# Five groups of constant products taken out of TensorE's queue in an eight-layer graph and expert network

## The chip, the cores and the metric

The kernel runs on one core of one Trainium2 chip. The metric is the device time of one execution in microseconds (us); what is compared is the median of several runs.

## The reference

A residual stream `x` of 625 nodes by 256 channels in float32 goes through eight layers. Each normalises `x` over its channels without scale or shift, computes a result from it, and adds it:

```
x = x + L0_gnn(layernorm(x), edges)      x = x + L0_ffn(layernorm(x))
x = x + L1_gnn(layernorm(x), edges)      x = x + L1_ffn(layernorm(x))
x = x + L2_gnn(layernorm(x), edges)      x = x + L2_ffn(layernorm(x))
x = x + L3_gnn(layernorm(x), edges)      x = x + L3_ffn(layernorm(x))
```

The change touches three of them. `L2_gnn` is two graph convolutions (`x @ W`, degree-normalised sum over the edges, batch norm, relu: 256 to 128 to 64 channels) and a last linear layer over the input and both results. `L2_ffn` is a mixture of 16 experts: gate logits `x @ gate_w`, the best two experts of each node, for each `relu(x @ w1 + b1) @ w2 + b2`, a weighted sum, and a layer norm. `L3_ffn` is slice attention with 8 heads: softmax over 64 slices for each node and head, slice tokens as weighted sums, attention among the 64 tokens of each head, tokens spread back over the nodes, an output product.

## The kernel before

The 625 nodes are five tiles (`NT`) of 125 rows (`TP`); `x`, the normalised `xn` and its transpose `xnT` stay in on-chip memory. The stages run one after the other, each in a block with one instruction stream for each engine, written by hand, with semaphores between them. An engine's queue is in order: an instruction that waits holds all behind it. A stage's first instruction on an engine comes after the stage before has ended on the engines.

Every stage starts alike. VectorE aggregates the statistics (`norm_vector`, line 193), GpSimd makes `rstd` (`norm_pool`, lines 202 and 203), VectorE writes the five tiles of `xn` (line 196), and TensorE turns each into two transposes as it comes (`norm_tensor`, line 212). ScalarE copies the transposes out as `xnT` in three instructions (`norm_scalar`, lines 218 and 220): the first two need eight of the ten transposes. Then TensorE multiplies with `xnT`.

What follows in the stages that the change touches:

- `l2_gnn`: twenty records of `xnT` by `w1` (line 1604); five products that spread the inverse root degrees over the partitions (line 1612), which need `diag` from VectorE (line 1567); ScalarE's copies of both (lines 1545 and 1550); then the product with the adjacency (line 1640), 313 and 312 columns.
- `l2_ffn`: the router (`gate_tensor`, line 1353: 16 columns for each tile), then VectorE's choice of two experts, rank and tables, and with these the fetches of the expert blocks.
- `l3_ffn`: logits for each tile (line 2307, two products of 512 columns, and line 2309, a one-row product for the bias); VectorE and ScalarE make the softmax; sums over the nodes (lines 2315 and 2317); the small products of the tokens; the turned softmax (line 2348); the turned attention (line 2355, needs `at`, line 2292); lines 2361, 2366 and 2372 up to the output.

A float32 product appears in the profile as two records, a transpose as one. `keep_clock(nc, m, n, bank)` issues `n` products of the identity with a ramp of 512 columns, all constants, into a bank of PSUM; nobody reads the result, and the products wait for no semaphore and signal none. It stands in five places: with 3 products ahead of `norm_tensor` in `l2_gnn`, `l2_ffn` and `l3_ffn` (lines 1597, 1943, 2300), with 2 ahead of the wait for `diag` in `l2_gnn` (line 1608), with 1 ahead of the wait for `at` in `l3_ffn` (line 2352). The stage `l1_ffn` (lines 1314 to 1366) starts with `norm_tensor` and has none; its first products are those of line 1318.

Of the kernel before, what the change touches and what calls it, by code (L numbers as in the profile page):

```python
# [987 lines left out]
    return ins  # L988


def keep_clock(nc, m, n, bank=7):


    for _ in range(n):
        nc.tensor.matmul(m.ps[:, bank, :], m.ident[:, :], m.iota[:, 0:512], start=True, stop=True, skip_group_check=True)  # L995


def mark(nc, m):


    return nc.tensor.matmul(m.ps[0:1, 7, 511:512], m.zeros[:, 0:1], m.zeros[:, 0:1], start=True, stop=True,  # L1001
                            skip_group_check=True)
# [487 lines left out]
def l2_gnn(nc, m, A):  # L1490
    D1, D2 = 128, 64
    with ExitStack() as ctx:
# [23 lines left out]
        def h_place(t, d):  # L1516
            return (6, t * d) if t < 4 else (7, 0)

        def fc_place(t):
            return 3 + t // 2, (t % 2) * C  # L1520

        @block.sync
        def _(sp):
            sp.dma_start(W[:, 0:1344], A["w_l2g"]).then_inc(s("w"), 16)
            sp.dma_start(b2[:, 0:3], A["l2g_small"]).then_inc(s("w"), 16)
# [68 lines left out]

        @block.tensor
        def _(pe):
            keep_clock(nc, m, 3)
            norm_tensor(nc, m, pe, st)
            pe.wait_ge(s("xnT_done"), XNT)
            pe.wait_ge(s("w"), 32)  # L1600
            for t in range(NT):
                b, c = h_place(t, D1)
                for k in range(KC):
                    ins = nc.tensor.matmul(m.ps[0:TP, b, c:c + D1], m.xnT[:, k, t * TP:(t + 1) * TP], w1[:, k, :],
                                           start=k == 0, stop=k == KC - 1)
                if t >= 3:
                    ins.then_inc(s("h_made0"), 1)
            keep_clock(nc, m, 2, bank=0)
            pe.wait_ge(s("diag"), NT)
            for t in range(NT):  # L1610
                b, c = (1, t * TP) if t < 4 else (2, 0)
                ins = nc.tensor.matmul(m.ps[:, b, c:c + TP], m.ones[0:TP, :], diag[:, t, :], start=True, stop=True)
                if t >= 3:
                    ins.then_inc(s("dinvT_made"), 1)

            def fc(*parts):

                for t in range(NT):
                    b, c = fc_place(t)
                    for lhsT, rhs in parts:  # L1620
                        if lhsT is not None:
                            lhsT = lhsT[:, t * TP:(t + 1) * TP]
                        nc.tensor.matmul(m.ps[0:TP, b, c:c + C], m.ones[0:1, 0:TP] if lhsT is None else lhsT, rhs,
                                         start=False, stop=False, skip_group_check=True)

            pe.wait_ge(s("adj"), NT)
            for n, (d, h) in enumerate(((D1, h1), (D2, h2))):
                if n == 1:
                    pe.wait_ge(s("xT"), 1)
                    for t in range(NT):  # L1630
                        b, c = h_place(t, D2)
                        ins = nc.tensor.matmul(m.ps[0:TP, b, c:c + D2], xT[0][:, t * TP:(t + 1) * TP], w2[:, :], start=True,
                                               stop=True)
                        if t >= 3:
                            ins.then_inc(s("h_made1"), 1)
                pe.wait_ge(s(f"h{n}"), NT)
                pe.wait_ge(s("dinvT"), 2)
                for i, (a, b) in enumerate(HALF):
                    for t in range(NT):
                        ins = nc.tensor.matmul(m.ps[0:d, 1 + i, 0:b - a], h[:, t, :], adj[:, t, a:b], start=t == 0,  # L1640
                                               stop=t == NT - 1)
                    ins.then_inc(s(f"o_made{n}"), 1)

                if n == 0:
                    for b in range(3, 6):
                        nc.tensor.matmul(m.ps[0:TP, b, :], m.zeros[:, 0:TP], m.zeros[:, :], start=True, stop=False,
                                         skip_group_check=True)
                    fc((None, m.row("L2_gnn_bfc", 1)), (m.xnT[:, 0, :], wfc[:, 0, :]), (m.xnT[:, 1, :], wfc[:, 1, :]))
                else:
                    fc((xT[0], wfc[:, 2, :]))  # L1650
            pe.wait_ge(s("xT"), 2)
            fc((xT[1][0:D2, :], wfc[0:D2, 3, :]))
            for b in range(3, 6):
                nc.tensor.matmul(m.ps[0:TP, b, :], m.zeros[:, 0:TP], m.zeros[:, :], start=False, stop=True,
                                 skip_group_check=True).then_inc(s("fc_made"), 1)


def l2_ffn(nc, m, A, slices):
# [5 lines left out]
    with ExitStack() as ctx:  # L1664
# [275 lines left out]
        @block.tensor  # L1940
        def _(pe):
            st.credit(pe, *[f"{n}{h}" for n in ("x_turned", "h_made0", "h_made1", "y_made") for h in range(2)])
            keep_clock(nc, m, 3)
            norm_tensor(nc, m, pe, st)
            gate_tensor(nc, m, pe, s, wr, NE)

            pe.wait_ge(s("lower"), 1)
            pe.wait_ge(s("chosen"), 1)
            for t in range(NT):
                for u in range(t + 1):  # L1950
                    nc.tensor.matmul(m.ps[0:TP, 6, t * NE:(t + 1) * NE], (lower if u == t else all16)[:, :], chosen[:, u, :],
                                     start=u == 0, stop=u == t)
            for u in range(NT):
                ins = nc.tensor.matmul(m.ps[0:TP, 7, 0:NE], all16[:, :], chosen[:, u, :], start=u == 0, stop=u == NT - 1)
            ins.then_inc(s("ranked"), 1)
            pe.wait_ge(s("slots"), 2)
            for v in range(2 * NT):
                ins = nc.tensor.matmul(m.ps[:, 3, 0:NB + 1], seat[:, v, :], which[:, v, :], start=v == 0, stop=v == 2 * NT - 1)
            ins.then_inc(s("who_made"), 1)

            def turn(i, h, more):

                pe.wait_ge(s(f"xb{h}"), i * 16 + 16 * more)
                for k in range(KC):
                    ins = nc.tensor.transpose(m.ps[:, h, k * P:(k + 1) * P], xb[h][:, k * P:(k + 1) * P], m.ident[:, :])  # L1965
                ins.then_inc(s(f"x_turned{h}"), 1)

            turn(0, 0, 1)

            def block_work(i, h, e):  # L1970
                pe.wait_ge(s(f"w0{h}"), (i + 1) * 16)
                pe.wait_ge(s(f"xT{h}"), i + 1)
                pe.wait_ge(s(f"hT{h}"), i * 4 + 1)
                for c in range(4):
                    for k in range(KC):
                        ins = nc.tensor.matmul(m.ps[:, 2 + c // 2 * 2 + h, (c % 2) * P:(c % 2 + 1) * P],  # L1976
                                               w1[h][:, (k * 4 + c) * P:(k * 4 + c + 1) * P], xT[h][:, k, :],
                                               start=k == 0, stop=k == KC - 1)
                    if c % 2:
                        ins.then_inc(s(f"h_made{c // 2}{h}"), 1)  # L1980
                turn(i, 1 - h, h + 1)
                pe.wait_ge(s(f"w1{h}"), (i + 1) * 16)
                pe.wait_ge(s(f"y_taken{h}"), i + 1)
                for c in range(4):
                    pe.wait_ge(s(f"hT{h}"), i * 4 + (c + 2))
                    ins = nc.tensor.matmul(m.ps[:, 6 + h, 0:C], hT[h][:, c, :], w2[h][:, c * C:(c + 1) * C],  # L1986
                                           start=c == 0, stop=c == 3)
                ins.then_inc(s(f"y_made{h}"), 1)

            for_blocks(pe, block_work)  # L1990
            pe.wait_ge(s("blocks_over"), 1)
            gate_turn(nc, m, pe, s, gate, gateT, NE, b2)
            pe.wait_ge(s("acc"), NT)
            slices.products(nc, m, pe)
# [193 lines left out]
def l3_ffn(nc, m, A, slices):  # L2188
    NH, D, G = 8, 64, 64
    SCALE = D ** -0.5  # L2190
    with ExitStack() as ctx:
# [105 lines left out]

        @block.tensor
        def _(pe):
            keep_clock(nc, m, 3)  # L2300
            norm_tensor(nc, m, pe, st)
            pe.wait_ge(s("xnT_done"), XNT)
            pe.wait_ge(slices.sem("wc"), 3)
            for t in range(NT):
                b = (3, 4, 5, 6, 7)[t]
                for k in range(KC):
                    nc.tensor.matmul(m.ps[0:TP, b, :], m.xnT[:, k, t * TP:(t + 1) * TP], wc[:, k, :, :].rearrange("p h g -> p (h g)"),  # L2307
                                     start=k == 0, stop=False)
                nc.tensor.matmul(m.ps[0:TP, b, :], m.ones[0:1, 0:TP], bc[:, :, :].rearrange("p h g -> p (h g)"), start=False,  # L2309
                                 stop=True).then_inc(s("logits"), 1)  # L2310
# [14 lines left out]
            for h in range(NH):  # L2325
                o = m.ps[0:D, 5, h * G:(h + 1) * G]
                for k in range(KC):
                    nc.tensor.matmul(o, wfx[:, k, h * D:(h + 1) * D], zT[:, k, h * G:(h + 1) * G], start=k == 0, stop=False)  # L2328
                ins = nc.tensor.matmul(o, m.row("L3_ffn_b_fx", 1)[:, h * D:(h + 1) * D], norm[0:1, h * G:(h + 1) * G], start=False,  # L2329
                                       stop=True)  # L2330
# [12 lines left out]
            for j in range(NH // 2):  # L2343
                for t in range(NT):
# [4 lines left out]
                                              m.ident[0:TP, 0:TP])  # L2349
                    if t >= 3:  # L2350
                        ins.then_inc(s("sw_turned"), 1)
            keep_clock(nc, m, 1, bank=0)
            pe.wait_ge(s("at"), 1)
            for h in range(NH):
                ins = nc.tensor.transpose(m.ps[0:G, 0, h * G:(h + 1) * G], at[:, h, :], m.ident[0:G, 0:G])
# [145 lines left out]
```

## Time and profile before

| | us |
|---|---|
| median of 3 runs | 918.96 (917.11 to 932.89) |
| the profiled execution | 917.52 |
| its span, first to last instruction | 915.7 |
| mean granted clock of TensorE over the span | 0.838 of full speed |
| TensorE busy with products | 725.0 (79%) |
| VectorE, ScalarE, GpSimd busy | 427.5, 197.4, 275.6 |

The page gives the span, the busy time of each engine, and the span in 40 equal slices (22.9 us each) with the granted clock of TensorE in tenths. The timeline gives instructions in order of time, merged where one line repeats. The page says of products that their ends are modelled and that they are pipelined: a group's time over its count is the spacing, which is shorter than the mean duration of one.

### The profile page before, as it was taken

What the parts mean: (1) busy time and instruction counts of PE and PEld (TensorE: products, weight loads), DVE (VectorE), ACT (ScalarE), POOL (GpSimd) and SP (SyncE); (2) the same over time, 40 slices, a digit from 0 to 9 for tenths busy, and PEclk for the clock granted to TensorE, in tenths of its full rate; (3) what the DMA queues carried; (4) which work ended last, traced back from release to release, by engine and by line L of the source; (5) the groups of instructions that cost most, each with busy time, mean ns of one, the idle gap of its engine ahead of it and who ended that gap; (6) DMA issues with size and microseconds to landing.
All of it is one profiled execution on the core that took longest, in us unless ns stands there. A gap on an engine that the chain in (4) does not pass through costs nothing. (4 is left out here: it accounts for less than half of the span.)

```text
span 915.7 us, 11725 instructions
## 1 busy us (share of the span) xinstructions
PE 725.0 (79%) x3152; PEld 499.2 (55%) x3153; DVE 427.5 (47%) x1192; ACT 197.4 (22%) x426; POOL 275.6 (30%) x247
## 2 busy tenths in 40 slices
PE   4889989898269377579869999785448997678977
PEld 2554434376248277557647777553347775443354
DVE  6867957562587745343332111614521115645410
ACT  4730000032122000056423444010012221101120
POOL 3888884000100288788240000101022216100000
PEclk8989999989569655579879999897569995798958
DMA  5979997099038233333121210100659972000001
GB/s 126 182 235 200 178 194 145 2 161 174 3 118 175 58 83 86 84 86 81 37 81 55 62 57 23 30 1 20 231 159 298 286 231 63 24 1 0 1 0 29
DMA packets 68705, 92.87 MB, mean 101 GB/s; under 512 B 23998, under 2 KB 53829, under 8 KB 67697
## 3 DMA queue, kind: packets, MB, share of 16 engines
q1 hardware_dynamic: 41710, 58.39, 26.4%
q0 software_dynamic: 22912, 26.42, 12.3%
q10 hardware_dynamic: 4026, 7.36, 2.4%
q8 instruction: 27, 0.44, 0.2%
q14 instruction: 30, 0.25, 0.1%
HBM read 83.71 MB, written 8.26 MB: 100 GB/s over the span
## 5 line engine op out<-in xcount | busy, mean ns | idle before, releaser
L1056 POOL DMA_INDIRECT l1g_G<-l_nodes,srci x80 | 101.7, 1271 | 30.4 <-issue 24.1
L564 PE MATMUL ps<-l0e_msg,l0e_oh 125*125 125x512 f32 x192 | 89.7, 614 | 3.0 <-DVE l0e_msg L494 2.5
L564 PEld LDWEIGHTS ps<-l0e_msg,l0e_oh 125*125 125x125 f32 x192 | 35.2, 192 | 48.0 <-issue 48.0
L1211 PE MATMUL ps<-l1g_wg,er_flat 125*125 125x257 f32 x192 | 49.7, 406 | 8.9 <-ACT l1g_wg L1075 6.1
L1342 DVE SCALAR_TENSOR_TENSOR l1f_acc<-ps,l1f_gate,l1f_acc 125x256 f32<-125x256 f32 x40 | 19.4, 484 | 73.6 <-PE ps L1314 73.6
L1331 ACT ACTIVATE l1f_h<-ps,l1f_coefs 128x313 f32<-128x313 f32 (+1 forms) x64 | 39.2, 613 | 57.8 <-PE ps L1318 57.8
L363 POOL DMA_INDIRECT mask_s<-l_nodes,srci x32 | 43.6, 1362 | 9.7 <-issue 9.7
L1211 PEld LDWEIGHTS ps<-l1g_wg,er_flat 125*125 125x125 f32 x192 | 36.1, 197 | 15.5 <-issue 10.0
L1770 POOL DMA_INDIRECT l2f_xb<-l_nodes,l2f_who_i x18 | 17.2, 955 | 87.5 <-PE ps L1965 59.8
L1976 PE MATMUL ps<-l2f_xT,l2f_w 128*128 128x128 f32 x272 | 35.8, 288 | 4.5 <-issue 2.8
L1199 PE MATMUL ps<-l1g_at,ident 80*125 80x125 f32 x160 | 34.8, 420 | 5.2 <-DVE l1g_tick L1144 4.7
L1976 PEld LDWEIGHTS ps<-l2f_xT,l2f_w 128*128 128x128 f32 x272 | 33.8, 200 | 8.8 <-issue 7.5
L1318 PE MATMUL ps<-xnT,l1f_w 128*128 128x312 f32 (+1 forms) x128 | 37.2, 452 | 1.0 <-ACT xnT L220 1.0
L1199 PEld LDWEIGHTS ps<-l1g_at,ident 80*125 80x125 f32 x160 | 33.9, 331 | 6.1 <-DVE l1g_tick L1144 5.3
L1811 ACT ACTIVATE l2f_hT<-ps,cols 128x128 f32<-128x128 f32 x68 | 19.7, 368 | 79.6 <-PE ps L1976 75.5
L363 POOL DMA_INDIRECT er_flat<-l_nodes,srci x24 | 31.5, 1314 | 14.2 <-issue 14.2
L1986 PE MATMUL ps<-l2f_w,l2f_hT 128*128 128x256 f32 x136 | 33.5, 390 | 2.3 <-ACT l2f_hT L1811 1.5
L1314 PE MATMUL ps<-l1f_w,l1f_h 128*125 128x256 f32 x160 | 35.2, 379 | 0.0
L1318 PE MATMUL ps<-l1f_h,l1f_w 128*128 128x312 f32 (+1 forms) x128 | 34.4, 427 | 0.0
L1075 ACT ACTIVATE l1g_wg<-l1g_G,l1g_w 125x256 f32<-125x256 f32 x80 | 33.8, 493 | 0.1
L1153 DVE TENSOR_TENSOR er_flat<-iota,dst 125x500 f32 x24 | 16.4, 682 | 36.8 <-PE ps L1001 30.5
L1532 POOL TENSOR_SCALAR l2g_dinv<-deg 125x5 f32<-125x5 f32 x1 | 0.2, 243 | 109.8 <-remote 109.8
(500 smaller groups left out, 1401.1 us busy)
## 6 DMA issues: line engine op xcount, KB each, us to landing
l2f_w<-in_l2f_w SPq DMA_DIRECT2D x34, 512.0 KB, 5.0
er_flat<-in_edge_attr SPq DMA_DIRECT2D x20, 480.0 KB
l1f_w<-in_l1f_w SPq DMA_DIRECT2D x24, 256.0 KB, 2.7
er_flat<-in_edge_attr SPq DMA_DIRECT2D x4, 1200.0 KB
er_flat<-end_rows SPq DMA_DIRECT2D x2, 2343.8 KB
l_results<-l2f_empty SPq DMA_DIRECT2D x1, 3328.0 KB, 14.1
mask_s<-end_rows SPq DMA_DIRECT2D x1, 2343.8 KB
l_results<-l2f_yb ACTq DMA_DIRECT2D x17, 128.0 KB, 4.7
```

The costliest lines, as they stand in the source:

```text
L363: pool.indirect_dma_start(out=xg[b][:, u, :], out_offset=None, in_=table, in_offset=bass.IndirectOffsetOnAxis(ap=m.srci[:, 4 * q + u:4 * q ...
L564: nc.tensor.matmul(m.ps[0:TP, bass.ds(tile, 1), :].rearrange("p b c -> p (b c)"), oh[b][:, u, k * TP:(k + 1) * TP], msg[b][:, u, :, :].rea ...
L1056: pool.indirect_dma_start(out=G[:, e, :], out_offset=None, in_=table, in_offset=bass.IndirectOffsetOnAxis(ap=m.srci[:, e:e + 1], axis=0),) ...
L1075: ins = nc.scalar.activation(wg[h][:, u, 0:C], G[:, 4 * q + u, :], ACT.Copy, scale=w[:, 4 * q + u:4 * q + u + 1])
L1199: ins = nc.tensor.matmul(arow[c % 3][:, u // 4, u % 4 * TP:(u % 4 + 1) * TP], m.ident[0:ET, e:e + 1].to_broadcast([ET, TP]), at[:, :], sta ...
L1211: nc.tensor.matmul(m.ps[0:TP, bass.ds(tile, 1), 0:C + 1].rearrange("p b c -> p (b c)"), oh[:, h, u, k * TP:(k + 1) * TP], wg[h][:, u, :], ...
L1314: ins = nc.tensor.matmul(m.ps[0:TP, k % 8, 0:C], src[:, j, part * TP:(part + 1) * TP], w[:, j, :], start=j == 0, stop=j == kin - 1)
L1318: ins = nc.tensor.matmul(m.ps[:, k % 8, 0:b - a], w[:, j, c * P:(c + 1) * P], src[:, j, a:b], start=j == 0, stop=j == kin - 1)
L1331: nc.scalar.activation(hT[layer][e][:, c, a:b], m.ps[:, k % 8, 0:b - a], ACT.Relu, bias=bias, scale=scale)\
L1811: nc.scalar.activation(hT[h][:, c, :], m.ps[:, 2 + c // 2 * 2 + h, (c % 2) * P:(c % 2 + 1) * P], ACT.Relu, bias=m.col("L2_ffn_b1")[:, bass ...
L1976: ins = nc.tensor.matmul(m.ps[:, 2 + c // 2 * 2 + h, (c % 2) * P:(c % 2 + 1) * P], w1[h][:, (k * 4 + c) * P:(k * 4 + c + 1) * P], xT[h][:, ...
L1986: ins = nc.tensor.matmul(m.ps[:, 6 + h, 0:C], hT[h][:, c, :], w2[h][:, c * C:(c + 1) * C], start=c == 0, stop=c == 3)
```

## The change

The helper `keep_clock` and its five calls are removed: twelve products, 24 records of 512 columns. Nothing else is changed.

```diff
-def keep_clock(nc, m, n, bank=7):
-    for _ in range(n):
-        nc.tensor.matmul(m.ps[:, bank, :], m.ident[:, :], m.iota[:, 0:512], start=True, stop=True, skip_group_check=True)
...
@@ l2_gnn, tensor
-            keep_clock(nc, m, 3)
             norm_tensor(nc, m, pe, st)
...
                 if t >= 3:
                     ins.then_inc(s("h_made0"), 1)
-            keep_clock(nc, m, 2, bank=0)
             pe.wait_ge(s("diag"), NT)
...
@@ l2_ffn, tensor
-            keep_clock(nc, m, 3)
             norm_tensor(nc, m, pe, st)
             gate_tensor(nc, m, pe, s, wr, NE)
...
@@ l3_ffn, tensor
-            keep_clock(nc, m, 3)
             norm_tensor(nc, m, pe, st)
...
                     if t >= 3:
                         ins.then_inc(s("sw_turned"), 1)
-            keep_clock(nc, m, 1, bank=0)
             pe.wait_ge(s("at"), 1)
```

## Rows read from the trace of the kernel before

**Rows 1.** The page: header, and the granted clock in 40 slices.

```profile
span 915.7 us, 11725 instructions
...
PEclk8989999989569655579879999897569995798958
```

**Rows 2.** Timeline, start of `l2_gnn`: start, us, engine, line, names, count, idle before.

```profile
586.24 4.20 PE L995 MATMUL ps<-iota,ident 128*128 128x512 f32 x6 [1.99 <-PEq L1386]
...
589.82 1.71 DVE L196 TENSOR_SCALAR xn<-x,mv,rstd 125x256 f32<-125x256 f32 x5 [3.13 <-POOL rstd L203]
...
590.28 1.73 PE L212 MATMUL ps<-ident,xn 125*128 125x125 f32 x10
...
593.12 2.45 PE L1604 MATMUL ps<-l2g_W,xnT 128*125 128x128 f32 x20 [1.11 <-ACT xnT L220]
...
594.54 1.05 DVE L1567 TENSOR_SCALAR l2g_diag<-ident,l2g_dinv 125x125 f32<-125x125 f32 x5
...
595.41 1.88 PE L995 MATMUL ps<-iota,ident 128*128 128x512 f32 x4
...
597.13 1.28 PE L1612 MATMUL ps<-l2g_diag,ones 125*128 125x125 f32 x10
...
600.58 5.50 PE L1640 MATMUL ps<-l2g_adj,l2g_h 125*128 125x313 f32 x20 [2.18 <-ACT l2g_h L1550]
```

**Rows 3.** Timeline, start of `l2_ffn`.

```profile
638.54 5.36 PE L995 MATMUL ps<-iota,ident 128*128 128x512 f32 x6 [7.27 <-issue]
...
640.31 1.71 DVE L196 TENSOR_SCALAR xn<-x,mv,rstd 125x256 f32<-125x256 f32 x5 [1.64 <-POOL rstd L203]
...
643.73 1.23 PE L212 MATMUL ps<-ident,xn 125*128 125x125 f32 x10
...
646.18 3.58 PE L1353 MATMUL ps<-l2f_wr,xnT 128*125 128x16 f32 x20 [1.22 <-ACT xnT L220]
```

**Rows 4.** Timeline, start of `l3_ffn`.

```profile
827.39 4.80 PE L995 MATMUL ps<-iota,ident 128*128 128x512 f32 x6 [8.38 <-PEq L2108]
...
829.65 1.71 DVE L196 TENSOR_SCALAR xn<-x,mv,rstd 125x256 f32<-125x256 f32 x5 [1.82 <-POOL rstd L203]
...
832.02 1.23 PE L212 MATMUL ps<-ident,xn 125*128 125x125 f32 x10
...
834.47 1.98 PE L2307 MATMUL ps<-l3w_wc,xnT 128*125 128x512 f32 x4 [1.22 <-ACT xnT L220]
...
837.44 1.98 PE L2307 MATMUL ps<-l3w_wc,xnT 128*125 128x512 f32 x4
```

**Rows 5.** Timeline, the turned attention of `l3_ffn`.

```profile
884.53 1.76 PE L995 MATMUL ps<-iota,ident 128*128 128x512 f32 x2
...
887.53 0.64 PE L2355 MATMUL ps<-ident,l3f_at 64*64 64x64 f32 x8 [1.24 <-DVE l3f_at L2292]
...
888.85 3.18 PE L2361 MATMUL ps<-l3f_atT,l3f_v 64*128 64x64 f32 x16 [0.68 <-ACT l3f_atT L2244]
```

**Rows 6.** Timeline, start of `l1_ffn`, a stage without constant products.

```profile
467.55 1.71 DVE L196 TENSOR_SCALAR xn<-x,mv,rstd 125x256 f32<-125x256 f32 x5 [1.65 <-POOL rstd L203]
...
468.02 2.34 PE L212 MATMUL ps<-ident,xn 125*128 125x125 f32 x10 [6.28 <-DVE xn L196]
...
471.38 11.15 PE L1318 MATMUL ps<-xnT,l1f_w 128*128 128x313 f32 x32 [1.01 <-ACT xnT L220]
```

**Rows 7.** Stretches: length, busy us (count) of PE, PEld, DVE, ACT, POOL; PEclk, DMA, GB/s.

```profile
466.30:476.40 10.10, 7.37 (x20) 5.28 (x21) 2.83 (x6) 2.34 (x5) 9.20 (x12) 0.50 0.46 156
...
647.30:649.80 2.50, 2.46 (x12) 2.35 (x12) 0.01 (x1) 0.00 (x0) 0.00 (x0) 0.50 1.08 384
...
831.60:864.00 32.40, 31.11 (x72) 10.28 (x70) 16.20 (x28) 6.41 (x11) 0.00 (x0) 1.00 0.00 0
869.10:884.50 15.40, 13.14 (x64) 8.99 (x63) 2.05 (x3) 4.04 (x9) 0.00 (x0) 0.50 0.00 0
...
886.20:889.40 3.20, 1.28 (x14) 1.03 (x14) 1.20 (x3) 0.59 (x1) 0.00 (x0) 1.00 0.00 0
```

## The prediction

> **What bounds the kernel now.** I read the page's header and its line of granted clock first [rows 1]. The span is 915.7 us, and the digits of the clock move between full speed and about half of it: TensorE runs now at 2.4 GHz, now at 1.2 GHz. So a product of the same shape has two prices. Then I read the four places of the five groups as timelines [rows 2 to 5]. The reader is to see there, for each group, when the first normalised tile is ready for TensorE and when the transposes start: the difference is what a group costs as a wait. Last come a stage of the same build that has no such group [rows 6], and stretches between the moments at which the clock changes [rows 7], which say at what level each piece of work ran.
>
> In all these places the end of the work hangs on TensorE's chain: transposes, ScalarE's copies of them, the products that need the copies. TensorE's queue is in order, so whatever stands ahead of the transposes and is unfinished when the first tile comes delays the chain.
>
> **Unit prices.** A constant product is two records. Six records took 5.36 us wholly at the low level [rows 3], 0.89 us each. Four took 1.88 us at the high one [rows 2], 0.47 each. The first group of rows 2 took 4.20 us for six: x us at the low level with x + (6 - x/0.89) 0.47 = 4.20 gives x of about 2.9 us, and then the clock rose. Router products (16 columns, weights of 125) ran twelve in 2.46 us low, 0.205 each [rows 7]. Products of 128 columns with the same weights ran twenty in 2.45 us high, 0.12 each [rows 2]; at the low level I estimate 0.21.
>
> **The twin.** The first expert stage (line 1318) has the same normalisation and no constants. Its first tile operation starts at 467.55, its first product at 471.38, 3.83 us later, with ten transposes in 2.34 us [rows 6]. With the constants the same distance is 593.12 - 589.82 = 3.30 [rows 2], 646.18 - 640.31 = 5.87 [rows 3] and 834.47 - 829.65 = 4.82 [rows 4]. The twin's clock stayed low up to 476.4 [rows 7], 5.0 us after its first product. I carry both numbers, 3.83 and 5.0, over to the changed stages.
>
> **Part 1, graph stage, six and four records (lines 1597, 1608).** What goes: the first group ends at 590.4, only 0.3 us after the first tile is ready (589.82 + 0.34), so as a wait it costs next to nothing, and it had raised the clock before the transposes. By the twin the products of line 1604 start at 593.65, 0.53 later. All twenty now run low, 20 x 0.21 = 4.2, to 597.85. The second group stood between them and the products of line 1612, whose operands were ready at 594.54 + 1.05 = 595.59, so its 1.7 us (595.41 to 597.13) were on the path and go. The ten products of line 1612 took 1.28 high; the clock should rise at 593.65 + 5.0 = 598.65, so 0.8 us run low and cost 0.4 more: end at 599.55. Before it was 598.41. Sum +1.1 us. ScalarE's work behind it and the adjacency products (line 1640) shift with it. Bounds: -1.3 if the clock is up for all of it (0.1 less queue, 1.4 less second group, 0.2 of slack), +7 if the first 5.5 us of line 1640 [rows 2] fall into the low level as well.
>
> **Part 2, second expert stage, six records (line 1943).** The first tile is ready at 640.65, the transposes start at 643.73: 3.1 us of queue. By the twin the router's products start at 644.14 instead of 646.18, 2.04 earlier. Before, the twenty took 3.58, and only the twelve after 647.3 ran at the low level [rows 7]; the first eight took 3.58 - 2.46 = 1.12. All at the low level they take 20 x 0.205 = 4.1, so they end at 648.24 against 649.76. Sum -1.5 us. All that follows (ranking, tables, the fetch of the first block) waits for VectorE's read of them and moves up. Bounds: -3.5 (transposes at once, products high), 0 (products lost in some new wait).
>
> Here a rule of the Trainium skill can be set against the rows. The rows show a router product, whose weights of 125 columns outlast its 16, at 0.205 us low [rows 7] and at 0.14 (1.12 over eight) where most ran high. "TensorE: Matmul & The Clock Gate", section "LDWEIGHTS (loading the stationary operand)", gives a weight load as its columns over 1.2, in ns, one figure whatever the clock; in float32, in two passes, that would be an estimate of 0.21 us per record. By it the router's products would take 4.2 us before as well, and this part would come to -2.0. The trace disagrees (3.58), and the sum keeps -1.5.
>
> **Part 3, slice attention, six records (line 2300).** The first tile is ready at 830.0, the transposes start at 832.02: 2.0 us of queue. By the twin the first logits products start at 833.48 instead of 834.47, 1.0 earlier. But the clock had risen before them, and the whole stretch from 831.6 to 864.0 ran high with TensorE busy 31.1 of 32.4 us [rows 7]. Now 5.0 us of it run low, which does 2.5 us of high work: +2.5. VectorE and ScalarE take the logits behind TensorE and hide none of this. Sum +1.5 us. Bounds: -1.0 (clock as before) to +14 (low through all logits, below).
>
> **Part 4, before the turned attention, two records (line 2352).** The group ends at 886.3; the operand it precedes is ready only at 887.5, when the eight transposes of line 2355 start [rows 5]. As a wait it costs nothing. But the clock was low from 869.1 to 884.5 and high from 886.2 to 889.4 [rows 7]: without it I expect no rise there. The eight transposes take 1.1 instead of 0.64, and the 0.55 us of line 2361 that ran high (888.85 to 889.4) cost as much again. Sum +1.0 us. Bounds: 0 and +1.3, since TensorE was busy 1.28 us in that stretch.
>
> **The sum.** +1.1 - 1.5 + 1.5 + 1.0 = +2.1 us. The profiled execution took 917.52 us, its span and 1.8 around it, and gives 919.6; the median of the runs is 918.96, 1.4 above the profiled one, and gives 921.1. The measured value is a median, so I say 921. No DMA, no other engine's instruction and no semaphore is changed; the transfer queues merely start their share earlier or later with the stages.
>
> **Rival 1, queue without clock (not slower).** If the clock rises at the same places from the real work, only the queue's cost is left: part 1 -1.3 + 0.5 = -0.8 (the transposes still low), part 2 -2.0 and the products as before or better, -2.0 to -3.4, part 3 -1.0, part 4 0. That is -3.8 to -5.2, say 914.5 against the median. For it: six constants cost up to 3.1 us of sure queue. Against it: the twin, whose clock came 5.0 us after its first product. It decides where the rise comes within 1 us of the first products. Chance 0.13.
>
> **Rival 2, the logits stay at the low level (slower).** The stretch from 869.1 to 884.5 shows TensorE busy 13.1 of 15.4 us at 1.2 GHz throughout [rows 7]: being busy does not alone raise the clock. A third of the logits products use a single row (line 2309), as the constants did not. If the clock stays low through the five logits tiles (2.97 us each, 834.47 to 837.44, so 14.8 us) [rows 4], part 3 becomes -1.0 + 14.8 and the sum +14.4: 933. If it stays low to 864.0, 31.1 is added, sum +30.7: 950, beyond two per cent. It decides where the rise comes later than some 10 us into the logits. For the middle ground, a rise 7 to 10 us in, the price is another 1 to 2.5, which my own range holds. Against it: two thirds of these products are full ones, and once up the clock held for 32 us. Chance 0.12, of which 0.03 for the long form.
>
> **Rival 3, the graph stage loses the clock again.** With the second group gone, 2.2 us of waiting for ScalarE (598.41 to 600.58) follow a thin stretch; if the clock falls there, the adjacency products pay up to 5.5 more: sum +7.6, 926.5. Chance 0.08.
>
> **How the numbers follow.** Forecast 0.67, with its own range from 918 to 924; rival 1 0.13, rival 2 0.12, rival 3 0.08. The range from 914.5 to 928 takes in the forecast, rival 3 and the milder half of rival 1, and leaves out the other half (0.07) and rival 2 (0.12), two in ten. A measurement of this kernel can tell about 2 per cent, 18 us, from no change: faster by more 0.01, within 0.96, slower by more 0.03 (the long form of rival 2).
>
> **What the changed profile would show.** Each step right: no records of the helper; products of line 1604 starting some 3.8 us after the first tile operation, 20 of them in over 4 us; router products likewise, ending 7.9 us after the first tile operation instead of 9.4; logits products at 0.85 us a record for the first 5 us, then 0.43; transposes of line 2355 over 1 us at a granted clock of 0.50. The prediction is wrong if the clock is high when the first products of a stage start, if the logits run low for over 10 us, or if a stage far from the four places changes its length.

## The result and the profile after

| | before | after |
|---|---|---|
| median, us (14 runs each) | 924.68 (917.11 to 932.89) | 930.35 (926.14 to 937.78) |
| profiled execution, us | 917.52 | 926.14 |
| its span, us | 915.7 | 924.3 |
| mean granted clock of TensorE | 0.838 | 0.820 |

The ratio of after to before is 1.010, with a 95% interval from 1.0073 to 1.0126: slower by 9.2 us (6.7 to 11.7) on 924. The medians of all runs differ by 5.7; the ratio, here and below, is taken over the runs that are not over 1.5% above the fastest of their kernel. The three runs shown ahead of the prediction had a median of 918.96; with eleven more it is 924.68, and single runs of the unchanged kernel scatter over 16 us. The profiled execution of before is one of its shortest.

The page after, the granted clock in 40 slices:

```profile
PEclk8889999989569655579879999697569995786958
```

Against [rows 1] most digits are alike: slices of 23 us are too coarse for what follows.

The start of the graph stage, lines as in [rows 2] (after, a line number is lower by 7 to 12):

```profile
591.89 1.70 DVE L196 TENSOR_SCALAR xn<-x,mv,rstd 125x256 f32<-125x256 f32 x5 [3.13 <-POOL rstd L203]
592.36 2.35 PE L212 MATMUL ps<-ident,xn 125*128 125x125 f32 x10 [6.00 <-DVE xn L196]
...
595.72 4.63 PE L1596 MATMUL ps<-l2g_W,xnT 128*125 128x128 f32 x20 [1.01 <-ACT xnT L220]
...
604.17 7.19 PE L1631 MATMUL ps<-l2g_adj,l2g_h 125*128 125x313 f32 x20 [2.18 <-ACT l2g_h L1543]
```

The twin's distance of 3.83 us is there, and the twenty products run low: 4.63 instead of 2.45. What was not in the sum stands in the last line: the adjacency products take 7.19 us instead of 5.50. The stretches between the clock's changes say why (columns as in [rows 7]):

```profile
584.40:601.20 16.80, 9.79 (x40) 8.39 (x39) 9.42 (x34) 1.34 (x3) 2.88 (x4) 0.50 0.13 41
601.40:604.70 3.30, 1.12 (x8) 0.89 (x7) 0.00 (x0) 2.04 (x7) 0.00 (x0) 1.00 0.00 0
604.90:608.10 3.20, 3.20 (x8) 2.09 (x7) 0.00 (x0) 0.00 (x0) 0.00 (x0) 0.50 0.00 0
608.30:635.40 27.10, 23.55 (x97) 14.70 (x96) 7.04 (x26) 2.95 (x7) 1.59 (x4) 1.00 0.00 1
```

The clock rose 5.6 us after the first product, when the dense stretch was nearly over. TensorE was then busy for 1.1 of 3.3 us, and the clock fell 0.6 us after the adjacency products had begun; 3.4 us later, inside them, it was back.

The router of the second expert stage, as in [rows 3]:

```profile
645.44 1.71 DVE L196 TENSOR_SCALAR xn<-x,mv,rstd 125x256 f32<-125x256 f32 x5 [1.64 <-POOL rstd L203]
645.91 2.35 PE L212 MATMUL ps<-ident,xn 125*128 125x125 f32 x10 [9.54 <-DVE xn L196]
...
649.27 4.38 PE L1346 MATMUL ps<-l2f_wr,xnT 128*125 128x16 f32 x20 [1.01 <-ACT xnT L220]
```

The products end 8.21 us after the first tile operation (653.65 - 645.44), against 9.45 before.

The logits of the slice attention, as in [rows 4], and the turned attention, as in [rows 5]:

```profile
834.35 1.71 DVE L196 TENSOR_SCALAR xn<-x,mv,rstd 125x256 f32<-125x256 f32 x5 [1.82 <-POOL rstd L203]
...
838.18 3.78 PE L2296 MATMUL ps<-l3w_wc,xnT 128*125 128x512 f32 x4 [1.01 <-ACT xnT L220]
841.88 2.07 PE L2298 MATMUL ps<-l3w_bc,ones 1*125 1x512 f32 x2
843.88 3.56 PE L2296 MATMUL ps<-l3w_wc,xnT 128*125 128x512 f32 x4
...
848.42 1.98 PE L2296 MATMUL ps<-l3w_wc,xnT 128*125 128x512 f32 x4
...
895.09 1.06 PE L2343 MATMUL ps<-ident,l3f_at 64*64 64x64 f32 x8 [2.80 <-DVE l3f_at L2282]
896.83 3.67 PE L2349 MATMUL ps<-l3f_atT,l3f_v 64*128 64x64 f32 x16 [0.68 <-ACT l3f_atT L2234]
```

```profile
838.20:847.00 8.80, 8.80 (x10) 0.50 0.00 0
```

The first tile takes 5.70 us instead of 2.97, the second 4.54. TensorE was busy without a break for 8.8 us before the clock rose (the last fence has TensorE's columns alone).

Stage lengths, each from the first aggregate of statistics (line 193) to the next such point (for the second expert stage its closing layer norm, for the slice attention the end of the span):

| us | graph stage | second expert stage | slice attention |
|---|---|---|---|
| before | 51.99 | 128.11 | 88.31 |
| after | 55.04 | 127.06 | 92.21 |
| difference | +3.05 | -1.05 | +3.90 |

The three make +5.9 of the 8.6 us between the two spans. The other 2.7 lie in stages whose instructions are the same, 2.1 of them ahead of the graph stage. One profile is little to read such a difference from: over the fourteen profiles of this study the graph stage begins anywhere from 585.2 to 591.8, though no edit touches what comes ahead of it.

### The profile page after: what moved, and what is told of

Same layout as the page of the kernel before. It is cut to its first block and busy times, and to the rows that moved or that the text cites. A ratio compares the mean times of both kernels' runs of the same rounds, so it can differ in the third digit from the quotient of the medians.

```text
span 924.3 us, 11677 instructions
## 1 busy us (share of the span) xinstructions
PE 724.4 (78%) x3128; PEld 502.9 (54%) x3129; DVE 427.7 (46%) x1192; ACT 197.4 (21%) x426; POOL 275.2 (30%) x247
## 3 DMA queue, kind: packets, MB, share of 16 engines
q0 software_dynamic: 22912, 26.42, 12.1%
## 5 line engine op out<-in xcount | busy, mean ns | idle before, releaser
L212 PE MATMUL ps<-ident,xn 125*128 125x125 f32 x70 | 14.7, 387 | 39.1 <-DVE xn L196 39.1
L212 PEld LDWEIGHTS ps<-ident,xn 125*128 125x128 f32 x70 | 12.2, 203 | 42.9 <-DVE xn L196 41.7
## 6 DMA issues: line engine op xcount, KB each, us to landing
l_results<-l2f_yb ACTq DMA_DIRECT2D x17, 128.0 KB, 4.6
```

The lines of the kernel that those rows point to most:

```text
L212: nc.tensor.transpose(out, m.xn[:, t, k * P:(k + 1) * P], m.ident[0:TP, 0:TP]).then_inc(st.sem("xn_turned"), 1)
```

## The experiments

Each run's total is given against the kernel before on the same chip, in us of some 924 with its 95% interval; stage lengths are those of its one profile, in the order of the table above.

| kernel | total against before | stages |
|---|---|---|
| graph stage's two groups out | +2.0 (-0.6 to +4.6) | 55.1, 127.8, 88.3 |
| expert stage's group out | +0.1 (-3.0 to +3.1) | 51.8, 128.0, 88.3 |
| slice attention's two groups out | +3.4 (+0.2 to +6.7) | 54.7, 127.3, 92.2 |
| all five with one row | +12.1 (+7.2 to +17.1) | 58.6, 130.0, 94.7 |
| second group out | +0.7 (-2.5 to +4.0) | 52.3, 127.1, 88.1 |
| group ahead of the turned attention out | +1.3 (-2.0 to +4.6) | 62.5, 125.4, 89.1 |
| changed, full logits first | +6.7 (+3.4 to +9.9) | 55.0, 127.2, 91.2 |
| fitted groups | -1.8 (-4.6 to +1.1) | 51.9, 124.4, 87.8 |
| changed, wait for ScalarE filled | +2.2 (+0.2 to +4.2) | 54.9, 127.2, 92.2 |
| moved and fitted | -4.3 (-7.0 to -1.7) | 52.1, 124.1, 87.8 |
| changed again | +8.6 (+5.2 to +12.0) | 55.2, 127.1, 92.2 |
| moved, fitted, more waits filled | -8.8 (-11.8 to -5.7) | 51.4, 124.3, 87.8 |

**Parts of the change, one at a time.** The graph stage's two groups:

```diff
-            keep_clock(nc, m, 3)
             norm_tensor(nc, m, pe, st)
...
-            keep_clock(nc, m, 2, bank=0)
             pe.wait_ge(s("diag"), NT)
```

> Only the two groups of the graph stage are removed. Theory (the constants buy clock, the loss is the sum of the stages): the graph stage grows by 2 to 3 us as in the changed kernel's profile (+3.1), the stages behind it by nothing but chance, total +3 to +5. Rival (the loss of 9 us comes from other places, for instance where instructions or transfers come to lie): total within 1 us of before, or the early stages grow too.

The stage is 55.1 us, as in the changed kernel, and its adjacency products again take 7.19. The total, +2.0, lies under the theory's range with its centre, and the interval holds the rival's 1 us as well as +3 to +4.6: it decides nothing. The stage length fits the theory, but see below what this stage does in kernels that keep its groups.

The second expert stage's group:

```diff
-            keep_clock(nc, m, 3)
             norm_tensor(nc, m, pe, st)
             gate_tensor(nc, m, pe, s, wr, NE)
```

> Only the group of the second expert stage is removed. Theory: the constants there cost 3.1 us of queue and give 0.7 us of clock, so the end of the router's products moves from 9.4 us after the first tile operation to 8.2, total -1 to -1.5. Rival (each group is worth its clock, this one too): total +1 or more.

```profile
640.54 2.35 PE L212 MATMUL ps<-ident,xn 125*128 125x125 f32 x10 [9.53 <-DVE xn L196]
643.89 4.38 PE L1353 MATMUL ps<-l2f_wr,xnT 128*125 128x16 f32 x20 [1.01 <-ACT xnT L220]
```

This is the timeline of that kernel's router. Its products start 3.35 us after the transposes and end at 648.27, as in the changed kernel. The stage as a whole is 128.0 against 128.1: the 1.2 us gained ahead of the choice of experts was not seen at the end of the stage. The total, +0.1 (-3.0 to +3.1), was forecast at -1 to -1.5 and cannot tell.

The slice attention's two groups (lines 2300 and 2352):

> Only the two groups of the slice attention are removed. Theory: the logits run 5 to 9 us at the low level, the turned attention and line 2361 a further 1 us, total +3 to +5, the largest of the three. Rival (elsewhere): total within 1 us.

The stage is 92.2, once more the changed kernel's length; the total, +3.4, fits the theory, and its interval leaves out zero, though not the rival's 1 us. The three totals add to +5.5, each uncertain by about 3.

The same profile has something that the theory did not ask for: its graph stage, which keeps both groups and has the instructions of before, is 54.7 us, and its adjacency products took 7.19. More on this below.

**The same queue, without the clock.** Each constant product keeps its 512 columns and its place and uses one row of the array:

```diff
-        nc.tensor.matmul(m.ps[:, bank, :], m.ident[:, :], m.iota[:, 0:512], start=True, ...
+        nc.tensor.matmul(m.ps[:, bank, :], m.ident[0:1, :], m.iota[0:1, 0:512], start=True, ...
```

> All five groups stay in the queue, but each constant product uses one row of the array instead of 128: the same 24 records of 512 columns. No result changes. Theory (the worth is clock, and one-row products do not raise it): the queue's cost stays, the clock's gift goes, so it is slower than the kernel without the groups by the queue's 3 to 6 us, +12 to +15 against before, with the constants at 0.89 us a record throughout. Rival (any product in the queue raises the clock, or the worth is not the clock): as before, within 2 us.

The start of its graph stage, timeline and stretch:

```profile
586.24 5.45 PE L995 MATMUL ps<-iota,ident 1*128 1x512 f32 x6 [2.14 <-PEq L1386]
591.62 2.35 PE L212 MATMUL ps<-ident,xn 125*128 125x125 f32 x10
594.98 4.62 PE L1604 MATMUL ps<-l2g_W,xnT 128*125 128x128 f32 x20 [1.01 <-ACT xnT L220]
```

```profile
586.30:599.30 13.00, 11.99 (x36) 8.01 (x36) 6.11 (x25) 1.34 (x3) 2.88 (x4) 0.50 0.17 53
```

Six records take 5.45 us, 0.91 each, and the clock stays low behind them: TensorE was busy 12.0 of 13.0 us at half clock, and the transposes took 2.35 us, where behind the full constants they took 1.73 [rows 2]. All three stages are longer than in the changed kernel, by 3.5, 2.9 and 2.5 us, and the total of +12.1 is where the theory put it. In the expert stage this is the queue: the transposes start 5.7 us after the stage's beginning instead of 2.6. In the graph stage 0.6 of the 3.5 is clock, as the adjacency products took 7.82 us instead of 7.19. In the slice attention it is not the queue:

```profile
845.36 3.58 PE L2307 MATMUL ps<-l3w_wc,xnT 128*125 128x512 f32 x4 [1.01 <-ACT xnT L220]
```

```profile
836.70:848.50 11.80, 10.79 (x20) 4.83 (x20) 2.06 (x10) 2.62 (x4) 1.93 (x3) 0.50 0.00 1
```

The logits start 2.7 us later than in the changed kernel, but the rise comes 3.2 us after the first of them instead of 8.9 and gives this back. The 2.5 us are lost behind the logits, where the clock fell at 879.3, among the small products of the tokens, which in the changed kernel ran high. So the three lengths came out near the theory in part by luck. What the run shows is that one-row products in these places give no gain: it rules out that any product in the queue would do. Beyond that it does not say how a rise depends on the rows of a product.

**The second group alone.** Line 1608 is removed, line 1597 stays:

> Only the second group of the graph stage (two products ahead of the wait for diag) is removed, the first stays. The prediction's step: its 1.7 us stand on the path, so the products of line 1612 start 1.4 us earlier; the graph stage shortens from 52.0 to 50.6. Rival (it holds the clock over the 2.2 us wait for ScalarE that follows): the clock falls inside the adjacency products, which then take about 7.2 instead of 5.5 us, and the stage stays at 52 or grows to 53.

```profile
598.27 2.45 PE L1604 MATMUL ps<-l2g_W,xnT 128*125 128x128 f32 x20 [1.11 <-ACT xnT L220]
600.79 1.38 PE L1612 MATMUL ps<-l2g_diag,ones 125*128 125x125 f32 x10
604.35 7.19 PE L1640 MATMUL ps<-l2g_adj,l2g_h 125*128 125x313 f32 x20 [2.18 <-ACT l2g_h L1550]
```

Both happened. The products of line 1612 start 2.52 us after those of line 1604 instead of 4.01 [rows 2], 1.5 earlier; the adjacency products take 1.7 more. The stage is 52.3, as the rival said. That the missing group is the reason for the 1.7 is not shown by this one profile, as two kernels that keep it paid them too.

**The group ahead of the turned attention alone** (line 2352):

> Only the one product ahead of the turned attention is removed. The prediction's step: no rise at 886, line 2355 takes 1.06 instead of 0.64 us and line 2361 3.67 instead of 3.18; the slice attention grows by 0.9 to 1.0 us from 88.3 to 89.3. Rival (it does nothing): 88.3.

```profile
898.38 1.06 PE L2355 MATMUL ps<-ident,l3f_at 64*64 64x64 f32 x8 [2.80 <-DVE l3f_at L2292]
900.12 3.67 PE L2361 MATMUL ps<-l3f_atT,l3f_v 64*128 64x64 f32 x16 [0.68 <-ACT l3f_atT L2244]
```

As predicted: 1.06 and 3.67, and the stage 89.1, 0.8 longer. But the same profile shows the graph stage, whose instructions are those of before, at 62.5 us. Its stretches:

```profile
607.30:613.90 6.60, 6.60 (x26) 4.11 (x25) 3.08 (x10) 0.00 (x0) 0.48 (x2) 1.00 0.01 2
614.10:630.90 16.80, 16.00 (x39) 9.29 (x38) 0.48 (x3) 2.04 (x6) 0.12 (x1) 0.50 0.00 0
```

and in its timeline, the final linear layer's first products with their one-row biases:

```profile
613.03 0.69 PE L1623 MATMUL ps<-rows,ones 1*125 1x256 f32 x2
613.66 1.79 PE L1623 MATMUL ps<-l2g_W,xnT 128*125 128x256 f32 x4
615.38 1.21 PE L1623 MATMUL ps<-rows,ones 1*125 1x256 f32 x2
```

The clock fell at 614 while TensorE was busy without a break, in the stretch that mixes one-row products with full ones, and stayed low for 16.8 us of which 16.0 were busy. The adjacency products ahead of it had been low as well, with both of the stage's groups in place:

```profile
603.64 7.18 PE L1640 MATMUL ps<-l2g_adj,l2g_h 125*128 125x313 f32 x20 [2.17 <-ACT l2g_h L1550]
```

```profile
603.80:607.10 3.30, 3.30 (x7) 2.19 (x8) 0.00 (x0) 0.00 (x0) 0.00 (x0) 0.50 0.00 0
```

Together that is a loss of 10 us in a stage that no edit touched, and a likely source of the 16 us over which the unchanged kernel scatters; no profile of the unchanged kernel shows it. So each stage has to be compared over all profiles, not between two:

| stage | profiles that keep its groups as before | profiles without them |
|---|---|---|
| graph | 52.0, 51.8, 51.9, 54.7, 62.5 | 55.0, 55.0, 55.1, 55.2 |
| second expert | 128.1, 127.8, 127.3, 127.1, 125.4 | 127.1, 127.1, 127.2, 127.2, 128.0 |
| slice attention | 88.3, 88.3, 88.3, 88.1 | 92.2, 92.2, 92.2, 92.2 |

Left are the kernel before and those whose edits lie in other stages, right the changed kernel, its repeat, and those that lack the stage's groups and add nothing in it. Only in the slice attention do the two sides stand apart. In the graph stage the adjacency products took 5.50 us in three of the five profiles on the left and 7.19 and 7.18 in the other two; on the right they took 7.19 in all four. What the groups are worth there on the mean is not shown, and in the expert stage no difference is seen at its end.

**Full logits first.** In the changed kernel, the full products of two tiles go ahead of the two one-row biases:

```diff
+            logits_full(0)
+            logits_full(1)
+            logits_bias(0)
+            logits_bias(1)
-            for t in range(NT):
+            for t in range(2, NT):
```

> The changed kernel, with the logits of the slice attention in another order: the full products of the first two tiles, then their two one-row bias products, then the rest as before. Same computation. Theory (the one-row products are a third of the logits' time and delay the rise, which came 8.9 us after the first product): the rise comes 4 to 6 us after the first product and the stage shortens from 92.2 to 90 to 91 us. Rival (the rise comes when it comes, whatever the rows): 92.2 within 0.5.

```profile
841.57 6.26 PE L2295 MATMUL ps<-l3w_wc,xnT 128*125 128x512 f32 x8 [1.01 <-ACT xnT L220]
```

```profile
829.80:846.70 16.90, 7.48 (x16) 4.10 (x17) 7.08 (x22) 2.62 (x4) 2.56 (x4) 0.50 0.01 1
846.90:877.40 30.50, 29.72 (x89) 10.74 (x87) 18.43 (x28) 4.34 (x7) 0.00 (x0) 1.00 0.00 0
```

The rise comes 5.2 us after the first product instead of 8.9, and the stage shortens by 1.0 us to 91.2. With the order of before and no constants the rise came 8.8 to 8.9 us after the first product in four profiles and the stage was 92.2 each time, so the order is the likely reason. It is not shown to be the only thing that sets the rise: with the one-row constants ahead, and the logits in the order of before, it came after 3.2 us.

**Fitted groups.** In the second expert stage and the slice attention one product goes ahead of the transposes, where TensorE waits at least 1.8 us anyway, and one behind them, in the wait for ScalarE:

```diff
-            keep_clock(nc, m, 3)
+            keep_clock(nc, m, 1)
             norm_tensor(nc, m, pe, st)
+            keep_clock(nc, m, 1)
```

> The kernel before, with the three products ahead of the transposes of the second expert stage and of the slice attention replaced by one ahead of them and one behind them, in the wait for ScalarE's copies. Theory (a constant product costs only where it outlasts the wait it stands in): the transposes start with the first tile, the router's products end 1.5 to 2.5 us earlier and the logits start 1 us earlier; total -2 to -4 if the clock still rises before the logits, 0 if it rises during them. Rival (the clock needs the three in a row): the logits run 5 us or more at the low level, total 0 to +3.

```profile
643.39 2.35 PE L212 MATMUL ps<-ident,xn 125*128 125x125 f32 x10 [0.22 <-DVE xn L196]
645.53 1.51 PE L995 MATMUL ps<-iota,ident 128*128 128x512 f32 x2
646.88 2.25 PE L1353 MATMUL ps<-l2f_wr,xnT 128*125 128x16 f32 x20
```

The transposes start with the first tile, the router's products run high in 2.25 us, and the stage shortens by 3.7 us. The router's products end 6.2 us after the first tile operation instead of 9.4, more than the 1.5 to 2.5 forecast. The logits start 0.5 us earlier, not 1, and the clock rises 1.2 us after the first of them; the slice attention shortens by 0.5. The total of -1.8 lies just outside the forecast, with an interval that holds all of it and zero.

**The wait for ScalarE filled.** The changed kernel with two products behind line 1612:

```diff
                     ins.then_inc(s("dinvT_made"), 1)
+            keep_clock(nc, m, 2, bank=0)
```

> The changed kernel with two constant products put behind the products of line 1612 (of before), in the 2.2 us in which TensorE waits for ScalarE ahead of the adjacency products. Theory (the clock, once risen, is lost again in the thin stretch ahead of the adjacency, which costs 1.7 us): the adjacency products take 5.5 instead of 7.2 us and the graph stage 53.4 instead of 55.1. Rival (the extra 1.7 us are the late rise alone): the stage stays at 55.1 or grows.

```profile
602.24 1.89 PE L993 MATMUL ps<-iota,ident 128*128 128x512 f32 x4
604.58 5.50 PE L1637 MATMUL ps<-l2g_adj,l2g_h 125*128 125x313 f32 x20 [0.45 <-issue]
...
631.49 3.68 PE L1620 MATMUL ps<-l2g_W,l2g_xT 64*125 64x256 f32 x10 [2.54 <-ACT l2g_xT L1550]
```

The adjacency products are back at 5.50, as in both later kernels that have products in this wait (5.50 each); of the eleven profiles without, three show 5.50. Three of three against three of eleven supports that the thin stretch ahead of them is what costs the 1.7 us; one profile alone would not. The stage did not get to the expected 53.4: at 54.9 its length is the rival's, because the clock fell later instead, in the last products of the stage (3.68 us; 2.42 in the changed kernel's profile). Against the changed kernel in the same comparison the total fell from +8.6 to +2.2 (the medians are 3.3 us apart), far more than the stage lengths of the two profiles say (0.3).

**Moved and fitted.** The fitted kernel, with the second group behind line 1612 rather than ahead of the wait for `diag`:

> The fitted kernel (one product ahead of the transposes and one behind them in the second expert stage and the slice attention) with the second group of the graph stage moved from ahead of the wait for diag to behind the products of line 1612, into the wait for ScalarE. Theory: the products of line 1612 start 1.4 us earlier and the clock is held, the graph stage goes from 51.9 to 50.4, the second expert stage and the slice attention stay at 124 to 127 and 87.8; total -3 to -5 against before. Rival (what the move gives is noise beside the clock's chance in other stages): -1 to -2.

Total -4.3, inside the forecast; its interval touches the rival and overlaps that of the fitted kernel, whose three stages are as long (264.0 us together, here 263.9), so what the move gives is not shown. The graph stage is 52.1, not the expected 50.4. The adjacency products start 6.1 us after those of line 1604 instead of 7.46 [rows 2], the 1.4 us gained; the stage's last products then run low, 3.77 instead of 2.42 us:

```profile
631.04 3.77 PE L1623 MATMUL ps<-l2g_W,l2g_xT 64*125 64x256 f32 x10 [2.55 <-ACT l2g_xT L1552]
```

The kernel above lost most of its gain in the same place. In both the clock fell 1.0 us after these products had begun, behind a wait of 2.55 us for ScalarE.

**The changed kernel again**, the same source:

> The changed kernel itself once more, beside the others on one chip. If the stages' sum in the profiles (+3.1, -0.5, +3.9) is all, the total is +6 to +7 and the graph stage and the slice attention show 55 and 92 us again; if the +9 of the first comparison stands, 2 to 3 us lie in stages that the change does not touch and the profile shows them longer.

+8.6 (5.2 to 12.0), and 55.2, 127.1, 92.2. The loss is reproduced in total and in the stages. It does not decide between the two expectations: the interval holds both, and while the profile is 4.8 us longer than that of before ahead of the graph stage, kernels that differ there in nothing are spread over 6.6 us.

**More waits filled.** The moved and fitted kernel with three more products in the second half of the graph stage:

```diff
                             ins.then_inc(s("h_made1"), 1)
+                    keep_clock(nc, m, 1, bank=0)
...
+            keep_clock(nc, m, 2, bank=0)
             pe.wait_ge(s("xT"), 2)
```

> The moved and fitted kernel with three more constant products in the graph stage, one behind the products of the second convolution (a wait of 1.0 us for ScalarE) and two ahead of the wait for the second batch norm (2.5 us). In one profile (only the turned group removed) this stage took 62.5 us instead of 52, with the clock low from 614 to 631. Theory (such rarer losses lie behind the part of the difference that the ordinary stage lengths do not add up to, and thin stretches cause them): no gain in an ordinary profile (52 us), but the mean over runs falls by 1 to 2 us beside the moved and fitted kernel's -4.3, and the scatter shrinks. Rival (the losses are decided before these places, or do not matter): -4.3 within 1.5, same scatter.

```profile
627.92 1.88 PE L995 MATMUL ps<-iota,ident 128*128 128x512 f32 x4
630.63 2.42 PE L1623 MATMUL ps<-l2g_W,l2g_xT 64*125 64x256 f32 x10 [0.84 <-ACT l2g_xT L1552]
```

```profile
595.30:633.00 37.70, 35.10 (x154) 22.51 (x153) 10.89 (x41) 6.34 (x17) 1.59 (x4) 0.99 0.00 0
```

The clock was high for all of the stage's products, and nothing was delayed. The total is -8.8 (5.7 to 11.8), the fastest kernel of the study: 915.61 us median against 922.91 of before beside it. The direction is the theory's. The size is not: it stands 4.5 us below the moved and fitted kernel's -4.3, where the theory had 1 to 2, the two were run on different chips, and their intervals overlap. Nor did the scatter shrink (909 to 923), which is the rival's.

## Why the prediction was wrong

**The sign was right, and the place in the slice attention.** A kernel without the groups is slower, and the clock is the main reason: the twin's 3.83 us came back in all three stages with the first products low, one-row products in the same places gave no gain, and the two groups of the slice attention alone brought its 3.9 us. No rise came before the turned attention (low up to 905.1).

**Part 1, +1.1 forecast, +1.5 measured up to the end of line 1612** (10.10 us after the first tile operation instead of 8.59; 4.63 instead of my 4.2 for the twenty products). The step that failed is the one after it: "the adjacency products (line 1640) shift with it". They pay 1.7. I had this as rival 3 at a chance of 0.08, with the wait for ScalarE behind a thin stretch as its cause, and with a price of 5.5 that was too large, because the clock returns inside the products. All five profiles without the second group and without a filled wait show 7.19. But the step was wrong on its other side too: it took 5.50 as what the products cost with the groups, and two of five kernels that keep both show 7.19 and 7.18. The profile of before was one in which the clock held, and the prediction read it as the rule.

**Part 2, -1.5 forecast, -1.2 measured** at the router's end. At the stage's end it was -1.0 in one kernel and -0.1 in another, and kernels that keep the group range from 125.4 to 128.1 there, so that "all that follows moves up" is not shown; which wait takes the gain stays open.

**Part 3, +1.5 forecast, +3.3 measured** (from the first tile operation to the first product behind the logits 22.95 us instead of 19.63). The start came 1.0 earlier as worked out. This is the failed term that the runs bear out best, the length of the low stretch, 5.0 us carried over from the twin, where it was 8.9, and 8.8 to 8.9 in three more profiles. The twin's products are all full ones; here a third of the time is one-row. I had written that down as an argument for rival 2, had even priced a rise after 7 to 10 us at another 1 to 2.5, and left the term at 5.0. Putting full products first brought it to 5.2 and gave 1.0 us back. Why it was 3.2 behind the one-row constants stays open.

**Part 4, +1.0 forecast, +0.9 measured** (0.42 and 0.49).

**The sum**: +2.1 forecast; the stages of the profiles make +5.9, and the comparison +9.2, at least 6.7. Of the shortfall between the first two 1.8 is the logits and 1.7 the adjacency, this second one against a profile in which the clock had held. What the stages leave over, some 3 us, is open, and more than that if the graph stage of before is often longer than 52.0. Two observations bear on it: the graph stage can lose 10 us when the clock falls among its one-row products, and products that fill waits there went with a change of the total that was larger than that of the profiled stage (6.4 against 0.3 us in one pair of kernels, 4.5 against 0.7 in the other). That the groups make such losses rarer is not shown, and the profiles at hand do not favour it: the stages of 54.7 and 62.5 us both keep the two groups, and the five without the first of them (the four above and the changed kernel with its wait filled) lie between 54.9 and 55.2.

**The base and the range.** I took 918.96 as the median of before, from three runs of which one read 932.89. Fourteen gave 924.68. Of the 9.35 us by which the measured median missed the forecast, 5.7 are the base. The range, up to 928, took in the bounds of the terms and not the scatter that stood in the table, 917 to 933.

**The weight-load rule.** Twenty router products took 4.38 us low, 0.22 a record, and 2.25 high, 0.11 a record, with weights of the same 125 columns. The Trainium skill, "TensorE: Matmul & The Clock Gate", section "LDWEIGHTS (loading the stationary operand)", gives a weight load as its columns over 1.2, in ns, from which the prediction had an estimate of 0.21 us a record. The runs agree with it at the low level and not at the high one, where the measurement decides: the sum was right to go by the rows.

## What to carry to other kernels

In this kernel the clock rose during or right behind the groups of 128-row constants ahead of the transposes. Behind those of one row it was still low when the next real products started. A group delayed the chain only where it outlasted the wait it stood in (by 3.1 us at worst): measure the wait and put no more into it than fit. Waits behind real work served as well as the queue ahead of it; which of the two is better was not tested. Look for the stretches in which the clock falls after a rise (one-row biases, small products, a wait for a copy), as the losses there are as large as the late rise at a stage's start. When the unchanged kernel scatters over 16 us, neither three runs nor one profile is a base for an effect of 1%. Before reading a stage's length as the effect of an edit, see what the same stage does in kernels whose edit lies elsewhere: here one such stage was 51.8 to 62.5 us.

## What the hardware showed that was not expected

- Being busy does not keep the clock. With the turned group out, it fell at 614 with TensorE busy throughout and stayed at 1.2 GHz for 16.8 us with 16.0 busy: for 10.7 us products of which over a third of the time was one-row, then products of 125 and 128 rows.
- A float32 product of one row takes as long as one of 128 rows (0.91 and 0.89 us a record at the low level). Behind six such records the clock was still low, 12.0 busy of 13.0 us at 1.2 GHz.
- Three constant products more in waits, 2.96 us of TensorE work and no visible delay: the two kernels' totals are 4.5 us apart (-4.3 and -8.8, on two chips, with intervals that overlap between -7.0 and -5.7), so whether the products did it is open.
